# ScalarE instead of GpSimd copies the next chunk's token columns in the routed experts

**Profiler page.** One profiled execution on the slowest core, in us unless ns is written; L12 is line 12 of the kernel. 1 busy time (PEld: TensorE's weight loads), 2 busy tenths in 40 slices (PEclk: granted clock), 3 DMA queues, 4 the chain that ended last, 5 costly groups with the idle time before them and its releaser, 6 DMA issues.

```text
span 289.2 us, 12925 instructions
## 1 busy us (share of the span) xinstructions
PE 250.5 (87%) x4627; PEld 184.6 (64%) x4629; DVE 163.1 (56%) x490; ACT 94.0 (33%) x284; POOL 87.9 (30%) x248
## 2 busy tenths in 40 slices
PE   4997899997799899998979999999999999698800
PEld 3765666553375358856867888788788787543700
DVE  0655796878469543016656667666666667424333
ACT  2344875454230110235323333334333333211000
POOL 1262221111005777102222223222222222103772
PEclk9996899999999999999999999999999999999985
DMA  6999994000001325401998869999999999733565
GB/s 196 328 394 410 404 401 157 2 2 1 2 0 37 109 96 165 160 16 50 329 390 286 300 236 331 358 410 415 416 410 411 415 412 409 312 83 94 174 214 164
DMA packets 32559, 68.69 MB, mean 238 GB/s; under 512 B 3966, under 2 KB 18715, under 8 KB 32539
## 3 DMA queue, kind: packets, MB, share of 16 engines
q1 hardware_dynamic: 25723, 61.60, 56.4%
q0 software_dynamic: 1536, 4.20, 4.7%
q10 hardware_dynamic: 5280, 2.62, 3.5%
HBM read 59.49 MB, written 8.91 MB: 237 GB/s over the span
## 4 chain that ended last, share of the span: by engine, by line
PE 66%; DMA 9%; DVE 8%; issue 5%; POOL 5%; ACT 3%; POOLq 1%; SPq 1%; ACTq 1%; DVEq 0%
PE bank L1039 23%; PE bank L961 14%; PE bank L1061 11%; DMA ring_gu<-n_L_ffn_routed_up_w_dram 5%; PE bank L973 5%; POOL xs_flat L463 5%; PE bank L874 3%; PE bank L926 2%; PE bank L909 2%; DMA slot_rows<-late 2%; DVE h_place L531 1%; ACT h_place L749 1%; DVE h_place L532 1%; DMA h_place<-in_L_xattn_kernel_q_dram 1%; DMA xs_flat<-slot_rows,slot_i 1%
## 5 line engine op out<-in xcount | busy, mean ns | idle before, releaser
L1039 PE MATMUL bank<-ring_gu,x_c 128*32 128x128 f32 x2528 | 86.8, 275 | 6.6 <-issue 2.6
L1039 PEld LDWEIGHTS bank<-ring_gu,x_c 128*32 128x32 f32 x2528 | 64.8, 109 | 20.3 <-issue 8.1
L1061 PE MATMUL bank<-ring_d,h_place 128*32 128x128 f32 x1264 | 51.8, 274 | 2.3 <-issue 1.6
L646 DVE TENSOR_TENSOR h_place<-h_place,bank 128x128 f32<-128x128 f32 x79 | 31.2, 395 | 33.2 <-PE bank L1039 30.9
L456 POOL COPY x_c<-xs_flat 128x32 f32 x79 | 16.6, 210 | 101.2 <-PE bank L1039 88.5
L1061 PEld LDWEIGHTS bank<-ring_d,h_place 128*32 128x32 f32 x1264 | 36.1, 109 | 7.7 <-DVE h_place L651 5.3
L792 ACT COPY late<-bank 128x128 f32 (+1 forms) x79 | 21.0, 266 | 57.5 <-PE bank L1061 57.5
L973 PE MATMUL bank<-shd,h_place 128*128 128x256 f32 x128 | 28.4, 380 | 2.1 <-DVE h_place L532 2.1
L651 DVE STREAM_TRANSPOSE h_place<-h_place 128x128 f32<-128x128 f32 x79 | 24.6, 311 | 9.9 <-PE bank L1061 1.7
L787 ACT ACTIVATE h_place<-bank 128x128 f32<-128x128 f32 x79 | 21.9, 277 | 23.6 <-PE bank L1039 19.3
L531 DVE SCALAR_TENSOR_TENSOR h_place<-h_place,bank 128x512 f32<-128x512 f32 x16 | 11.0, 686 | 32.5 <-ACT h_place L749 32.5
(11 more groups left out here) (132 smaller groups left out, 261.9 us busy)
## 6 DMA issues: line engine op xcount, KB each, us to landing
ring_gu<-L_ffn_routed_gate_w_dram SPq DMA_DIRECT2D x32, 512.0 KB, 9.4
ring_gu<-n_L_ffn_routed_up_w_dram SPq DMA_DIRECT2D x32, 512.0 KB, 10.3
ring_d<-L_ffn_routed_down_w_dram SPq DMA_DIRECT2D x32, 512.0 KB, 10.3
slot_rows<-late ACTq DMA_DIRECT2D x10, 256.0 KB, 6.5
x<-in_x_dram SPq DMA_DIRECT2D x4, 512.0 KB, 7.3
slot_rows<-zeros SPq DMA_DIRECT2D x1, 2048.0 KB, 20.4
late<-sorted_rows SPq DMA_DIRECT2D x8, 256.0 KB, 3.4
out_dram<-x SPq DMA_DIRECT2D x8, 256.0 KB, 2.4
```

What stands on the lines that cost most here:

```text
L646: v.tensor_tensor(h_r.rearrange("p (m f) -> p m f", m=KF), g_silu.rearrange(rows, m=KF), bank[1][:, 0:P].rearrange(rows, m=KF), ALU.mult). ...
L1039: ins = te.matmul(bank[g][q * LW:(q + 1) * LW, 0:P], x_c[:, k], ring_gu[:, s, g, k, q * P:(q + 1) * P], start=(k == 0), stop=(k == KD - 1))
L1061: ins = te.matmul(bank[2][r:r + LW, 0:DH], hT[:, f * LW:(f + 1) * LW], ring_d[:, s, f, a * DH:(a + 1) * DH], start=(m == 0), stop=(m == HA ...
```

**Old kernel.**

- time, median of 3 runs: 293.36 us (292.28 to 294.63)
- the profiled execution: its time, its span: 291.1 us, 289.2 us
- PE, DVE, ACT, POOL busy, share of the span: 87%, 56%, 33%, 30%
- chain that ended last: PE, DMA, DVE, issue, POOL, ACT: 66%, 9%, 8%, 5%, 5%, 3%
- routed chunks in the chain: from 132.46 us to about 257 us
- gate/up starts in the chain, 209.66 and, eight chunks on, 221.26 us: 1.45 us a chunk
- DMA in the slices from 188 us to 246 us: 409 to 416 GB/s
- DMA in the slices from 137 us to 188 us: 236 to 390 GB/s
- POOL L456 and L458, copies to `x_c`: x79 each, 210 ns each
- ACT L787 silu, ACT L792 copy of the down product: x79 each, 277 and 266 ns

**Reference program.**

```python
x = x + attention(layernorm(x), ctx, ctx, mask, ...)
h = layernorm(x).reshape(-1, 256)
shared_out = (silu(h @ shared_gate_w) * (h @ shared_up_w)) @ shared_down_w
logits = h @ gate_w
topk_ids = argmax(logits, -1)
xs = h * sigmoid(max(logits, -1))[:, None]
order = argsort(topk_ids)
g = ragged_dot(xs[order], routed_gate_w, tokens_per_expert)
u = ragged_dot(xs[order], routed_up_w, tokens_per_expert)
d = ragged_dot(silu(g) * u, routed_down_w, tokens_per_expert)
x = x + (shared_out + d[argsort(order)]).reshape(b, s, h)
```

**Patch.** The copies of `xsT` into `x_c` move from GpSimd's loop to ScalarE. For chunk c ScalarE loads the column of chunk c + 1, does silu of chunk c, copies the two halves for chunk c + 1, and then copies the down product of chunk c - 1. The first chunk's copies come ahead of the loop with column 0. The table `begin` holds 16-bit unsigned values in place of 32-bit ones, and its load has no range assertion. A clearing of part of `late` on GpSimd no longer waits in line with the copies, and signals ScalarE through a new semaphore.

```diff
-        begin = sb("begin", [1, P], I32)
+        begin = sb("begin", [1, P], U16)
...
             pool.wait_ge(table_ready, 3)
-            g_.memset(never_early, 0.0)
-            pool.wait_ge(begin_ready, 1)
-            pool.wait_ge(xsT_ready, NU + 1)
-            n_chunks = chunk_count(pool)
+            g_.memset(never_early, 0.0).then_inc(late_clear, 1)
             blocks = block_count(pool)
-            with pool.Fori(0, n_chunks) as c:
-                col = pool.value_load(begin[0:1, bass.ds(c, 1)], min_val=0, max_val=T)
-                pool.wait_ge(x0_used, c + FREE1)
-                g_.tensor_copy(x_c[:, 0], xsT[:, 0, bass.ds(col, LW)]).then_inc(x0_part, 1)
-                pool.wait_ge(u_done, c + FREE1)
-                g_.tensor_copy(x_c[:, 1], xsT[:, 1, bass.ds(col, LW)]).then_inc(x1_part, 1)
...
+            def column(c):
+                return nc.values_load(begin[0:1, bass.ds(c, 1)], engines=(mybir.EngineType.Activation,), min_val=0, max_val=T,
+                                      skip_runtime_bounds_check_because="held to the number of tokens where it is written")
+
+            def take_x(c, col):
+
+                act.wait_ge(x0_used, c + FREE1)
+                a_.copy(x_c[:, 0], xsT[:, 0, bass.ds(col, LW)]).then_inc(x0_part, 1)
+                act.wait_ge(u_done, c + FREE1)
+                a_.copy(x_c[:, 1], xsT[:, 1, bass.ds(col, LW)]).then_inc(x1_part, 1)
+
+            def chunk(c):
+
+                col = column(c + 1)
+                silu(c)
+                take_x(c + 1, col)
...
             act.wait_ge(zeros_out, 16)
+            act.wait_ge(begin_ready, 1)
+            act.wait_ge(xsT_ready, NU + 1)
+            act.wait_ge(late_clear, 1)
+            take_x(0, 0)
             for j in range(STORE):
-                silu(j)
+                chunk(j)
                 if j:
                     take_y(j - 1)
             with act.Fori(1, blocks) as b:
                 for j in range(STORE):
-                    silu(STORE * b + j)
+                    chunk(STORE * b + j)
                     take_y(STORE * b + j - 1)
...
             with act.Fori(STORE * blocks, n_chunks) as c:
-                silu(c)
+                chunk(c)
                 take_y(c - 1)
```

More of the change, by code:

```diff
@@ L270, in build_cross_attention_moe @@
         begin_ready = sem("begin_ready")
+        late_clear = sem("late_clear")
         y_taken = sem("y_taken")
```

**Estimate beforehand.** TensorE was taken to pace the routed chunks, with full DMA queues as second bound. Gains of 1.6 us in 40 chunks and about 0.3 us, against about 0.5 us lost, gave near 1.5 us: 291.8 us, range 287 to 300.

**Outcome.** The edit cost 0.9% of the run time.

The changed kernel took 296.33 us (median of 20 runs, 292.65 to 302.78), the kernel before 294.03 us in the same series (median of 20, 291.12 to 297.96). The ratio is 1.009, with a 95% interval of 1.006 to 1.012: the change costs about 2.6 us (0.009 of 294.03). The ratio compares the faster executions of each kernel alone, the medians all of them.

A forecast was written before the change was run, and what follows sets the result against it.

The forecast's parts named there:

- A gain from GpSimd's cap: Routed chunks: GpSimd's own cycle of 1.36 us, just under the chunk, goes; perhaps 0.04 us gained in 40 chunks, 1.6 us.
- The load fits into the 0.39 us: ScalarE's round: 0.34 us of load fits between the down copy's start and silu, if it runs beside the copy.
- The store issues, left out of the sum: ScalarE's round: silu, copies, load and register work were summed to 1.31 to 1.43 of 1.45 us, without store issues.
- The long load goes away: GpSimd's load, 0.29 us and once 1.06, leaves its cycle; the absent long load and assertion gain about 0.3 us.
- Two copies ahead of the first silu cost 0.5 us: Start of the routed chunks: two copies precede the first silu on ScalarE, a loss of about 0.5 us.
- The way to slower: ScalarE's load waits for down copy's end, silu and copies 0.25 us late: 8 us, 301 us; slower by over 1%: 0.32.
- Behind full DMA queues a faster chunk doesn't pay: From about 188 us DMA queues are full, so a faster chunk pays only in roughly the first 40 of 79.

**Why the prediction was wrong.**

The main cause of the measured loss is the register load of the column, which the change puts ahead of silu in ScalarE's in-order round. With silu and both copies behind it, the stretch from silu of chunk 26 to silu of chunk 74 takes 73.35 us, against 71.65 before. With the load taken out (all copies from column 0) it takes 71.65 again, and with the same load moved behind the copies 71.64. Each figure is from one profiled execution, but the five kernels without a load ahead of silu on ScalarE all lie between 71.64 and 71.75 us, and the three with it between 72.33 and 73.35. That 1.70 us is about two thirds of the 2.6 us that the ratio of 1.009 stands for.

The forecast was 291.8 us, a gain of 1.5 us; the measured 296.33 us is inside its range of 287 to 300 us, but on the other side of no change.

Point by point:

- **A gain from GpSimd's cap (forecast: 0.04 us in 40 chunks, 1.6 us).** The prediction took GpSimd's idle 0.92 us before each first copy for its own load and register work, and so a cap of 1.36 us on the chunk. This step failed, and with it the whole gain; the row that it read names TensorE's gate and up as what ended that idle time. With the table as 16-bit values and no assertion, the kernel before lost some 0.19 us of work from GpSimd's round, GpSimd still idled 0.89 to 0.92 us, and the kernel took 1.0025 (0.998 to 1.007) of the time before. The idle time was a wait for TensorE to free the buffer. The change was 0.46 us ahead at chunk 19, but from chunk 0 to 19 the profiled executions vary from 29.8 to 33.7 us, so that is no measured gain.
- **The load fits into the 0.39 us between down copy (ScalarE's copy of the down product out of PSUM) and silu (forecast: 0.34 us).** This step failed too, and it turned the sign. The load did run beside the copy, as hoped, and took 0.26 us, but with its register work, the wait instruction and the gaps between them silu came 0.46 us after the start of the down copy. The slack was read from two instructions' times without the gaps of the sequencer. With no store in the loop this costs 0.61 us in chunks 26 to 74 (72.33 against 71.72 us), and with the load taken out or moved behind the copies, stores and all, nothing.
- **The store issues, left out of the sum.** This term was put at nothing without a reason. ScalarE also issues the stores of the down products, 0.33 us each. Before, silu alone stood behind one, and it had time: moving all stores behind the loop left that stretch of the kernel before as it was (71.72 and 71.65 us). In the change the store and the load are passed one after the other, silu comes 0.98 us after the down copy, and the next chunk's copies behind it: 1.02 us in the same stretch (73.35 against 72.33 us with the stores behind the loop). Handing the issues to GpSimd gave 1.00 us of it back up to chunk 64.
- **The long load goes away (forecast: 0.3 us).** It didn't; it moved to ScalarE. The longest load took 1.06 us on GpSimd and 0.88 us on ScalarE in the change. In both it starts 0.6 to 1.0 us after the issue of the first store in the loop ended. With the stores behind the loop no load of the column took more than 0.31 us on GpSimd or 0.28 us on ScalarE, so it goes with the stores and not with the engine.
- **Two copies ahead of the first silu cost 0.5 us.** No cost shows: silu of chunk 0 started at 131.84 us, 0.20 us earlier than before. In the other six kernels it started between 131.60 and 134.55 us, so half a microsecond couldn't be seen either.
- **The way to slower (load after the copy, 0.25 us in each chunk, 301 us).** The side was right and the mechanism wasn't. The load runs beside the copy, and the time is 296.33 us.
- **Behind full DMA queues a faster chunk doesn't pay.** No gain came, so this wasn't tested. A slower chunk was hardly hidden: the last four chunks gave back 0.37 us, and the last weights were issued 5.12 us later and landed as much later.

What stays open is the rest of the 2.6 us, about 0.9 us, and the 4.20 us lost between chunks 19 and 26 in the profiled execution. There the first store's issue took 2.89 us, TensorE idled for 2.90 us on ScalarE's copy, and then ran at a mean clock of 0.60 for 4.30 us. With the stores behind the loop the changed kernel took 10.12 us for these chunks and not 14.90, so the loss goes with that store. With the load moved behind the copies the first issue in the loop took 1.71 us; in the kernel before, in the change without the load, and in the kernel before with 16-bit loads it took 0.40, 0.41 and 0.40 us. Five executions don't show whether the load on ScalarE makes that issue long or chance did. The traces hold one hint. A packet of the instruction queue q14 moved inside each of the two long issues (at 164.2 and 167.2 us), and each issue ended about 1.6 us after it; in the three executions with a short issue the nearest such packet was more than 10 us away. Program code that was still being fetched could thus have held the sequencer, and the load makes ScalarE's program longer. That isn't shown: with the stores behind the loop such a packet came at the same place, near chunk 20 (162.9 us), and no issue stood there to be held. The time ratios of the variants (1.0024 and 1.0044, each within about half a per cent) don't settle it either.

**What to carry to other kernels.**

An engine works its queue in order, so work put on it must be sized with all that stands in the round: register loads, address arithmetic, waits and DMA issues, which busy time leaves out (ScalarE was busy for 42% of the span here and late all the same). Where a load to a register is needed for a later instruction, put it where the engine waits anyway, not ahead of an instruction that others wait for. And an idle engine's gap is its own work only if it shrinks when that work is cut; try that before counting on it.

**What the runs showed of the hardware.**

- A load to a register took 0.26 to 0.29 us as a rule, and ran beside the same engine's copy (at 226.6 us beside the copy from 226.56 to 226.83). Loads were longer behind stores: 0.88 us once in the change, 1.06 us once on GpSimd before, 0.46 to 0.48 us behind GpSimd's pairs of stores. With no store in the loop the longest was 0.28 us on ScalarE and 0.31 us on GpSimd. The Trainium skill, "DMA: Bandwidth & Descriptors", Latency and other measured facts, gives a floor of about 600 ns for it; here the median was 264 ns on ScalarE, and the measurement decides.
- The issue of a 256 KB store in the loop took 0.33 us on ScalarE as a rule and 0.65 us on GpSimd. It took 2.89 us once in the change, while the DMA engines were at a share of 0.24, and 1.71 us once with the load moved, with all that followed on ScalarE behind it.
- After TensorE had been busy for only 0.84 of 3.70 us its clock fell to half, and the next 4.30 us had a mean of 0.60.
- Copying 128x32 float32 within SBUF took 217 ns on ScalarE and 210 ns on GpSimd, 3% apart.
